# An audio tower's attention residual moved from VectorE to GpSimd, with the norm's scale multiplied in early

## The chip, the cores and the metric

The kernel runs on one core of a Trainium2 chip. The metric is the device time of one execution in microseconds (us); the median of three executions of the kernel before is 579.11 us (577.56 to 580.06).

## The reference

The input x is (64, 4, 256), all in float32: 64 batches, 4 features, 256 places. Three layers follow each other, with a residual sum after the second and the third:

```
h = tok(x)                        # 4 -> 64 features, 8 steps up and down with a 64x64 matrix, relu
h = h + attn(layernorm(h))        # gated linear attention as a scan over 256 places
h = h + ffn(layernorm(h))         # 8 experts of two 64x64 layers each, mixed by a softmax of the mean
```

The part that the change touches is the end of attn and its residual sum. Per place and batch, with `hs` the output of the scan after its denominator and output gate:

```
rms = sqrt(mean(out * out, axis=-1) + 1e-08)
return out / rms * norm_scale     # norm_scale: one number for each of the 64 features
...
h = h + that
```

The kernel doesn't divide by the denominator first. It keeps the undivided output HR and forms one factor RSL for rms and denominator together, so that the new h is HH + RSL * HR * out_scale, where out_scale is norm_scale times a constant, one number for each partition.

## The kernel before, in words

Features lie on partitions: 64 features of one half of a group's batches on partitions 0 to 63, of the other half on 64 to 127. The batches are worked on in 8 groups of 8 batches; a group's tiles are 128 partitions by 1024 columns, handled as two halves of 512 (index h). HH holds h for all groups and stays on chip.

The kernel is a software pipeline of ten turns, it = 0 to 9, written out by hand: every engine has its own function `turn`, and the order of calls in it is the order of that engine's queue. In one turn three groups are under work: the mixing layers of group `it` (`mix`, turns 0 to 7), the attention of group a = it - 1 (`att`, turns 1 to 8), and the end of attention with the residual sum and the second norm of group l = it - 2 (`late`, turns 2 to 9). Semaphores carry what one engine waits for from another; their counts are cumulative. After the turns comes the expert stage, which the change does not touch.

The steps around the change, in the order of a turn with mix, att and late (turns 2 to 7):

- ScalarE squares HR into SQL (line 619, semaphore `sqo_out`). TensorE takes the mean of it, VectorE adds the denominator's part into RSL (line 1421), ScalarE makes its inverse root by a logarithm (line 679) and an exponential (line 683, semaphore `rr_out`).
- GpSimd multiplies, RSL = HR * RSL (line 476, `y_out`), one instruction for each half.
- VectorE's queue at that place is: the relus of the mixing's layer 4, the evictions of scores 0 and 1 (line 1321, PSUM times the causal mask into AT), the running maxima 0 and 1 (line 1452, a scan of `decay0` and LI into M), the residual update (line 1472, HH = RSL * out_scale + HH, `h2_out`, two instructions), the evictions of scores 2 and 3, running maxima 2 and 3, and, later, the evictions of scores 4 and 5, two products and scans for the denominator, the relus of the mixing's layer 6 and more.
- TensorE's queue behind the mixing's layer 5 is: center (line 894) of both halves of HH, each behind its `h2_out`; scores 4 and 5 (line 918), behind the evictions of scores 2 and 3, since they use the same PSUM banks; the mixing's layer 6.
- ScalarE squares what center gave (line 705), and so on to the second norm's factor; VectorE writes the normalized XN2 = HH * RSL (line 1525).
- GpSimd has, beside the product: two products NN * M (line 484), two products EO * RS_FS (line 490), and four additions of XN2 into `feat` (line 496).

HR is written again by VectorE (line 1541) at the end of the turn, behind `y_out`. Turn 8 has att and late but no mix, turn 9 only late; in turn 9 VectorE does the product as well. A second, exact path (`plain`), which runs only if the decays are too wide for the fast one, is compiled in and skipped at run time.

Of the kernel before, what the change touches and what calls it, by code (L numbers as in the profile page):

```python
# [7 lines left out]
ALU = mybir.AluOpType  # L8
# [38 lines left out]
def build(nc, x, tok_in, tok_W2, tok_W4, Wq, bq, Wk, bk, Wv, bv,  # L47
          Wg, bg, input_bias, norm_scale, Wr, br, W1, b1, g1, be1, m1, v1, W2, b2, g2, be2, m2, v2, Wo, bo, out):
    with ExitStack() as ctx:
# [3 lines left out]
        def sem(name):  # L53
            return ctx.enter_context(nc.semaphore(name))
# [163 lines left out]
        def bn_cols(name):  # L218
# [42 lines left out]
        q = {n: sem("plain_" + n) for n in (  # L261
            "proj_mm", "f", "i", "o", "k", "q", "v", "softplus", "lf", "li", "m", "t1", "lf2", "lg",
            "fs", "is", "eu", "ik", "u", "nn", "nq", "hr_cleared")}
# [6 lines left out]
        def after(engine, semaphore, count):  # L270

            if not isinstance(count, int) or count > 0:
                engine.wait_ge(semaphore, count)

        range_max, range_mm, range_all, wide_ready = (sem(n) for n in ("range_max", "range_mm", "range_all", "wide_ready"))
        pick_ready = sem("pick_ready")
# [12 lines left out]
        def settle(engine, it, mix, att, late):  # L289

            if mix:
                engine.wait_ge(s["rs2_out"], 2 * it)
                engine.wait_ge(s["xn2_out"], 2 * it - 2)
            if att:
                engine.wait_ge(s["h1_a"], it)
                engine.wait_ge(s["h1_v"], it)
            if late:
                engine.wait_ge(s["hr_out"], 2 * it - 2)
# [103 lines left out]
        def _(pool):  # L402
# [42 lines left out]
            def att_plain(g):  # L445
                pool.wait_ge(q["m"], SB * g + SB)
                nc.gpsimd.tensor_tensor(rowsof(LF_UT[:, :]), rowsof(LF_UT[:, :]), M3[:, :, 0:T], ALU.add)\
                    .then_inc(q["t1"], 1)
                pool.wait_ge(q["t1"], g + 1)
                nc.gpsimd.tensor_tensor(rowsof(LF_UT[:, :]), rowsof(LF_UT[:, :]), M3[:, :, 1:MW], ALU.subtract)\  # L450
# [15 lines left out]

            def turn(it, att, late, plain=False):
                a, l = it - 1, it - 2
                gl = l - G if plain else l
                last_late = it == G + 1 and not plain  # L470
                if plain:
                    settle(pool, it, False, att, late)
                if late and not last_late:
                    for h in range(2):
                        pool.wait_ge(s["rr_out"], 2 * l + h + 1)
                        nc.gpsimd.tensor_tensor(RSL[:, hs(h)], HR[:, hs(h)], RSL[:, hs(h)], ALU.mult)\  # L476
                            .then_inc(s["y_out"], 1)
                if att and plain:
                    att_plain(a - G)
# [18 lines left out]

            turn(1, True, False)
            turn(2, True, True)  # L500
            for it in range(3, G + 1):
                turn(it, True, True)


            def plain_turn(it, mix, att, late, plain):
                if att or late:
                    turn(it, att, late, plain)

# [26 lines left out]
        def _(act):  # L535
# [41 lines left out]
            def att_plain(a, g):  # L577
# [18 lines left out]
                for h in range(2):  # L596
                    act.wait_ge(q["proj_mm"], 12 * g + 10 + h + 1)
                    nc.scalar.activation(V[:, hs(h)], QB[h][:, :], ACT.Identity, bias=col("bv")).then_inc(q["v"], 1)
                act.wait_ge(q["lf2"], g + 1)
                nc.scalar.activation(RS_FS[:, :], LF_UT[:, :], ACT.Exp).then_inc(q["fs"], 1)  # L600
# [650 lines left out]
        def _(dve):  # L1251
# [139 lines left out]
            def turn(it, mix, att, late, plain=False):  # L1391
# [66 lines left out]
                if last_late:  # L1458
# [7 lines left out]
                    for h in range(2):  # L1466
                        dve.wait_ge(s["rr_out"], 2 * l + h + 1)
                        nc.vector.tensor_tensor(RSL[:, hs(h)], HR[:, hs(h)], RSL[:, hs(h)], ALU.mult).then_inc(s["y_out"], 1)
                if late:
                    for h in range(2):  # L1470
                        dve.wait_ge(s["y_out"], 2 * l + h + 1)
                        nc.vector.scalar_tensor_tensor(out=hh(gl, h), in0=RSL[:, hs(h)], scalar=out_scale,
                                                       in1=hh(gl, h), op0=ALU.mult, op1=ALU.add)\
                            .then_inc(s["h2_out"], 1)
# [219 lines left out]
```

## Time and profile before

| | |
|---|---|
| median of three executions | 579.11 us |
| the profiled execution | 577.8 us |
| its span, first to last instruction | 575.9 us |
| busy: TensorE / VectorE / ScalarE / GpSimd | 531.2 / 426.3 / 365.6 / 143.1 us |
| mean granted TensorE clock | 0.976 |

The profile is of one execution. In its rows PE is TensorE's matmuls, PEld its weight loads, DVE is VectorE, ACT ScalarE, POOL GpSimd; a letter q behind an engine's name is its sequencer, and "issue" a stretch in which the engine waited for nothing that the profile shows. L12 is line 12 of the kernel. An instruction's start is when it was issued to its engine, so that a time in which it is held up counts as its duration. Instructions of one engine overlap by some hundredths of a microsecond. Busy matmul time is not time at TensorE's peak, as matmuls are pipelined.

### The profile page before, as it was taken

What the parts mean: (1) busy time and instruction counts of PE and PEld (TensorE: products, weight loads), DVE (VectorE), ACT (ScalarE), POOL (GpSimd) and SP (SyncE); (2) the same over time, 40 slices, a digit from 0 to 9 for tenths busy, and PEclk for the clock granted to TensorE, in tenths of its full rate; (3) what the DMA queues carried; (4) which work ended last, traced back from release to release, by engine and by line L of the source; (5) the groups of instructions that cost most, each with busy time, mean ns of one, the idle gap of its engine ahead of it and who ended that gap; (6) DMA issues with size and microseconds to landing.
All of it is one profiled execution on the core that took longest, in us unless ns stands there. A gap on an engine that the chain in (4) does not pass through costs nothing.

```text
span 575.9 us, 11816 instructions
## 1 busy us (share of the span) xinstructions
PE 531.2 (92%) x4698; PEld 238.8 (41%) x4698; DVE 426.3 (74%) x731; ACT 365.6 (63%) x639; POOL 143.1 (25%) x156
## 2 busy tenths in 40 slices
PE   6999879899899999999999998885999999999995
PEld 5544434344354354454454442341533333333331
DVE  6559768967977977977986975954268888666665
ACT  2577459659759759749849849957344554555551
POOL 9400301140250150160160160160013323312210
PEclk9999989999999999999999999989599999999998
DMA  3340000000000000000000000000001221221122
GB/s 72 82 96 1 7 16 1 2 22 2 1 22 2 1 22 2 2 22 1 1 1 2 2 1 1 0 1 7 2 1 21 38 38 19 38 33 24 19 38 38
DMA packets 41145, 10.04 MB, mean 17 GB/s; under 512 B 39669, under 2 KB 39837, under 8 KB 41085
## 3 DMA queue, kind: packets, MB, share of 16 engines
q1 hardware_dynamic: 39941, 8.32, 8.0%
q0 software_dynamic: 768, 0.69, 0.6%
q8 instruction: 40, 0.66, 0.5%
q10 hardware_dynamic: 376, 0.21, 0.2%
q14 instruction: 20, 0.16, 0.1%
HBM read 4.62 MB, written 4.59 MB: 16 GB/s over the span
## 4 chain that ended last, share of the span: by engine, by line
PE 57%; DVE 28%; issue 6%; ACT 5%; SPq 2%; DMA 1%; DVEq 0%; POOL 0%; ACTq 0%; POOLq 0%
PE TB L971 9%; PE QB L1202 9%; PE TB L979 5%; PE TB L839 5%; DVE AT L1321 4%; PE QB L979 4%; DVE U L1302 4%; PE QB L894 3%; PE QB L901 3%; PE TB L949 3%; PE QB L874 2%; ACT LF_UT L656 2%; DVE V L1514 2%; DVE NN L1506 2%; DVE IK L1487 2%
## 5 line engine op out<-in xcount | busy, mean ns | idle before, releaser
L839 PE MATMUL TB<-U,w2T 64*64 64x512 f32 x896 | 149.1, 599 | 13.1 <-DVE U L1302 12.6
L551 ACT ACTIVATE U<-TB 128x512 f32<-128x512 f32 x144 | 81.3, 597 | 68.5 <-PE TB L821 68.2
L772 ACT ACTIVATE E<-TB,bn_t 128x512 f32<-128x512 f32 x112 | 70.9, 684 | 69.6 <-PE TB L971 69.6
L1302 DVE TENSOR_SCALAR U<-TB 128x512 f32<-128x512 f32 x112 | 73.0, 683 | 18.2 <-PE TB L821 18.1
L821 PE MATMUL TB<-X,w_in 42*64 42x512 bf16 x512 | 74.3, 381 | 3.9 <-DMA X<-x_parts_by_row 2.7
L971 PE MATMUL TB<-XN,fw 64*64 64x512 f32 x512 | 71.3, 612 | 3.7 <-issue 3.3
L839 PEld LDWEIGHTS TB<-U,w2T 64*64 64x64 f32 x896 | 48.6, 133 | 56.1 <-DVE U L1302 19.7
L874 PE MATMUL QB<-XC_IS,wproj 64*64 64x512 f32 x384 | 61.0, 604 | 2.9 <-ACT LI L665 2.7
L1202 PE MATMUL QB<-E,fwo 64*64 64x512 f32 x224 | 58.0, 590 | 0.8 <-DVE E L1632 0.8
L1202 PE MATMUL QB<-E,fwo_sw 64*64 64x512 f32 x224 | 57.3, 590 | 0.0
L1632 DVE SCALAR_TENSOR_TENSOR E<-QB,t_neg,AT 128x512 f32<-128x512 f32 x54 | 38.0, 746 | 21.8 <-PE QB L979 21.8
L476 POOL TENSOR_TENSOR RSL<-HR,RSL 128x512 f32<-128x512 f32 x14 | 17.6, 1280 | 145.2 <-ACT RSL L683 145.2
L1632 DVE SCALAR_TENSOR_TENSOR E<-TB,t_neg,AT 128x512 f32<-128x512 f32 x56 | 39.4, 745 | 15.0 <-PE TB L979 15.0
L484 POOL TENSOR_TENSOR IK<-NN,M 128x512 f32<-128x512 f32 x16 | 20.0, 1274 | 118.9 <-DVE NN L1506 118.9
L531 POOL TENSOR_TENSOR XC_IS<-XC_IS,HR 128x512 f32<-128x512 f32 x15 | 19.2, 1283 | 102.1 <-DVE XC_IS L1640 102.1
L979 PE MATMUL TB<-E,fw 64*64 64x512 f32 x296 | 42.2, 617 | 0.3 <-ACT H L567 0.2
L821 PEld LDWEIGHTS TB<-X,w_in 42*64 42x64 bf16 x512 | 23.3, 106 | 34.5 <-issue 26.9
L971 PEld LDWEIGHTS TB<-XN,fw 64*64 64x64 f32 x512 | 20.0, 135 | 38.2 <-ACT E L772 23.0
L1321 DVE TENSOR_TENSOR AT<-QB,causal 128x384 f32<-128x384 f32 x64 | 32.5, 548 | 1.9 <-PE QB L918 1.3
L874 PEld LDWEIGHTS QB<-XC_IS,wproj 64*64 64x64 f32 x384 | 18.8, 131 | 31.9 <-ACT LI L665 10.0
L1202 PEld LDWEIGHTS QB<-E,fwo 64*64 64x64 f32 x224 | 16.9, 133 | 32.2 <-issue 24.8
L918 PEld LDWEIGHTS QB<-Q,K 64*128 64x128 f32 x256 | 21.6, 186 | 19.7 <-issue 10.7
(252 smaller groups left out, 960.7 us busy)
## 6 DMA issues: line engine op xcount, KB each, us to landing
result<-V SPq DMA_DIRECT2D x64, 64.0 KB, 1.8
X<-x_parts_by_row SPq DMA_DIRECT2D x45, 48.0 KB
XN<-in_ffn_v SPq DMA_DIRECT2D x2, 256.0 KB, 4.8
XN<-in_ffn_g SPq DMA_DIRECT2D x2, 256.0 KB, 7.7
x_parts_by_row<-XN SPq DMA_DIRECT2D x3, 112.0 KB, 3.0
fw<-in_ffn_W POOLq DMA_DIRECT2D x2, 128.0 KB, 3.9
XN<-in_x SPq DMA_DIRECT2D x1, 224.0 KB, 2.8
X<-x_parts_by_row ACTq DMA_DIRECT2D x3, 48.0 KB
```

Of the source, the lines that this page charges most:

```text
L551: nc.scalar.activation(U3[:, 2 * j:2 * j + 2, 1:T + 1], rowsof(TB[j][:, :]), ACT.Relu)\
L772: nc.scalar.activation(H1[i % 2][:, k, :], TB[k][:, :], ACT.Relu, bias=bn_t[:, 0, p:p + 1]).then_inc(b["h1"], 1)
L821: mm = pe.matmul(TB[j][half[out_half], :], w_in[D * r:D * r + KA, 0, :], XB[D * r:D * r + KA, buf, 512 * j:512 * j + 512], start=(k == 0), ...
L839: pe.matmul(TB[j][half[r ^ (j in SWAPPED[k, late])], :], w2T[half[r], D * r:D * r + D], U3[half[r], 2 * j:2 * j + 2, 2 * down:2 * down + T ...
L874: mm = pe.matmul(bank[half[r ^ h], :], wproj[half[r], PROJ[p], :], XC_IS[half[r], hs(h)], start=True, stop=True)
L918: mm = pe.matmul(bank[:, T * c:T * c + w], K[half[k], f:f + C], Q[half[k], f:f + w], start=True, stop=True)
L971: mm = pe.matmul(banks[k][half[e], :], fw1[half[r], t % EP, D * e:D * e + D], XN2[half[r], HC * F:HC * F + HC], start=True, stop=True)
L979: mm = pe.matmul(banks[k][half[e ^ k], :], fw2[half[e], t % EP, D * e:D * e + D], hidden[half[e], k, :], start=True, stop=True)
L1202: mm = pe.matmul(QB[r][half[k], :], (fwo, fwo_sw)[k][half[r], p, :], src[half[r], k, :], start=(p == 0), stop=(p == EP - 1))
L1302: nc.vector.tensor_scalar(U3[:, 2 * j:2 * j + 2, 1:T + 1], rowsof(TB[j][:, :]), 0.0, None, ALU.max)\
L1321: nc.vector.tensor_tensor(AT[:, SB * (bb % 2) + bb // 2, :], QB[SCORE_BANK[bb]][:, 0:3 * C], causal[:, :], ALU.mult)\
L1632: nc.vector.scalar_tensor_tensor(out=rowsof(v[:, k, :]), in0=rowsof(bank[k] if bank else v[:, k, :]), scalar=t2_neg[:, k, t % EP:t % EP + ...
```

## The change

In turns 2 to 7 (mix, att and late) the residual update leaves VectorE. GpSimd multiplies HR by out_scale in place as soon as ScalarE has squared it, multiplies by RSL as before, and then adds the result to HH. In turns 8 and 9 and on the exact path everything stays. The semaphore `t1` of the exact path is folded into `lf2`, to make room for `hr_scaled`.

```
+        hr_scaled = sem("hr_scaled")
...
-            def turn(it, att, late, plain=False):
+            def turn(it, mix, att, late, plain=False):
...
+                if late and mix and not plain:
+                    for h in range(2):
+                        pool.wait_ge(s["sqo_out"], 2 * l + h + 1)
+                        nc.gpsimd.tensor_scalar(HR[:, hs(h)], HR[:, hs(h)], out_scale, None, ALU.mult)\
+                            .then_inc(hr_scaled, 1)
                 if late and not last_late:
                     for h in range(2):
+                        if mix and not plain:
+                            pool.wait_ge(hr_scaled, 2 * l + h + 1)
                         pool.wait_ge(s["rr_out"], 2 * l + h + 1)
                         nc.gpsimd.tensor_tensor(RSL[:, hs(h)], HR[:, hs(h)], RSL[:, hs(h)], ALU.mult)\
                             .then_inc(s["y_out"], 1)
+                if late and mix and not plain:
+                    for h in range(2):
+                        pool.wait_ge(s["y_out"], 2 * l + h + 1)
+                        nc.gpsimd.tensor_tensor(hh(l, h), RSL[:, hs(h)], hh(l, h), ALU.add).then_inc(s["h2_out"], 1)
...
@@ VectorE's turn
-                if late:
+                if late and (plain or not mix):
                     for h in range(2):
                         dve.wait_ge(s["y_out"], 2 * l + h + 1)
                         nc.vector.scalar_tensor_tensor(out=hh(gl, h), in0=RSL[:, hs(h)], scalar=out_scale,
```

## Rows read from the trace of the kernel before

**Rows 1.** The page: TensorE's busy time and the granted clock in 40 slices.
```profile
PE 531.2 (92%) x4698; PEld 238.8 (41%) x4698; DVE 426.3 (74%) x731; ACT 365.6 (63%) x639; POOL 143.1 (25%) x156
...
PEclk9999989999999999999999999989599999999998
```

**Rows 2.** Timeline of GpSimd: start, length, engine, line, operation, operands, count.
```profile
98.18 2.52 POOL L476 TENSOR_TENSOR RSL<-HR,RSL 128x512 f32<-128x512 f32 x2 [29.43 <-ACT RSL L683]
...
252.25 3.79 POOL L496 TENSOR_TENSOR feat<-feat,XN 128x256 f32<-128x256 f32 x4
...
318.78 2.53 POOL L476 TENSOR_TENSOR RSL<-HR,RSL 128x512 f32<-128x512 f32 x2 [19.07 <-ACT RSL L683]
```

**Rows 3.** Chain that ended last, turn 5: start, length, engine and line.
```profile
235.24 0.66 DVE HH L1472
...
236.03 1.74 PE QB L894 x8
237.77 0.90 PE QB L918 x8
...
238.75 1.02 DVE AT L1321 x2
...
248.38 0.79 DVE V_UT L1518 x4
```

**Rows 4.** Timeline of VectorE in turn 5.
```profile
223.24 2.34 DVE L1415 TENSOR_TENSOR_SCAN NC_<-reset,LF_UT 128x512 f32<-128x512 f32 x2 [1.51 <-ACT LF_UT L660]
...
233.98 1.26 DVE L1452 TENSOR_TENSOR_SCAN M<-decay,LI 128x256 f32<-128x256 f32 x2
235.16 1.39 DVE L1472 SCALAR_TENSOR_TENSOR HH<-RSL,col,HH 128x512 f32<-128x512 f32 x2
236.47 1.01 DVE L1321 TENSOR_TENSOR AT<-QB,causal 128x384 f32<-128x384 f32 x2
237.40 1.26 DVE L1452 TENSOR_TENSOR_SCAN M<-decay,LI 128x256 f32<-128x256 f32 x2
```

**Rows 5.** Timeline of TensorE's weight loads in turn 5.
```profile
236.66 0.22 PEld L894 LDWEIGHTS QB<-HH,center_mat 64*64 64x64 f32 x4 [0.44 <-issue]
237.70 0.73 PEld L918 LDWEIGHTS QB<-Q,K 64*128 64x128 f32 x8 [0.81 <-DVE AT L1321]
```

**Rows 6.** Timeline of ScalarE, turn 5 and the start of turn 6.
```profile
230.74 1.13 ACT L683 ACTIVATE RSL<-RSL 128x512 f32<-128x512 f32 x2
...
257.85 1.15 ACT L619 ACTIVATE SQL<-HR 128x512 f32<-128x512 f32 x2
```

**Rows 7.** Timeline of GpSimd in turn 5, the two products one by one.
```profile
231.43 1.28 POOL L476 TENSOR_TENSOR RSL<-HR,RSL 128x512 f32<-128x512 f32 x1 [19.07 <-ACT RSL L683]
...
232.66 1.28 POOL L476 TENSOR_TENSOR RSL<-HR,RSL 128x512 f32<-128x512 f32 x1
```

**Rows 8.** Timelines of VectorE and GpSimd: first scans of turns 2, 7, 8.
```profile
100.74 0.68 DVE L1452 TENSOR_TENSOR_SCAN M<-decay,LI 128x256 f32<-128x256 f32 x1
...
321.33 0.68 DVE L1452 TENSOR_TENSOR_SCAN M<-decay,LI 128x256 f32<-128x256 f32 x1
...
362.90 1.27 POOL L476 TENSOR_TENSOR RSL<-HR,RSL 128x512 f32<-128x512 f32 x1
...
363.28 1.44 DVE L1452 TENSOR_TENSOR_SCAN M<-decay,LI 128x256 f32<-128x256 f32 x1
```

**Rows 9.** Timelines of GpSimd and VectorE around 250 us, one by one.
```profile
249.33 1.28 POOL L490 TENSOR_TENSOR EO<-EO,RS_FS 128x512 f32<-128x512 f32 x1 [1.79 <-DVE V_UT L1518]
...
250.28 0.88 DVE L1525 TENSOR_TENSOR XN<-HH,RSL 128x512 f32<-128x512 f32 x1
...
250.56 1.73 POOL L490 TENSOR_TENSOR EO<-EO,RS_FS 128x512 f32<-128x512 f32 x1
...
251.08 1.76 DVE L1525 TENSOR_TENSOR XN<-HH,RSL 128x512 f32<-128x512 f32 x1
```

**Rows 10.** The page's costliest groups: an addition on GpSimd in the expert stage.
```profile
L531 POOL TENSOR_TENSOR XC_IS<-XC_IS,HR 128x512 f32<-128x512 f32 x15 | 19.2, 1283 | 102.1 <-DVE XC_IS L1640 102.1
```

More of the change, by code:

```diff
@@ L261, in build @@
         q = {n: sem("plain_" + n) for n in (
-            "proj_mm", "f", "i", "o", "k", "q", "v", "softplus", "lf", "li", "m", "t1", "lf2", "lg",
+            "proj_mm", "f", "i", "o", "k", "q", "v", "softplus", "lf", "li", "m", "lf2", "lg",
             "fs", "is", "eu", "ik", "u", "nn", "nq", "hr_cleared")}
@@ L447, in att_plain @@
                 nc.gpsimd.tensor_tensor(rowsof(LF_UT[:, :]), rowsof(LF_UT[:, :]), M3[:, :, 0:T], ALU.add)\
-                    .then_inc(q["t1"], 1)
-                pool.wait_ge(q["t1"], g + 1)
+                    .then_inc(q["lf2"], 1)
+                pool.wait_ge(q["lf2"], 2 * g + 1)
                 nc.gpsimd.tensor_tensor(rowsof(LF_UT[:, :]), rowsof(LF_UT[:, :]), M3[:, :, 1:MW], ALU.subtract)\
@@ L497, in turn @@
                             .then_inc(s["feat_out"], 1)
[L499 to L502, printed above, removed]
+            turn(1, True, True, False)
+            for it in range(2, G):
+                turn(it, True, True, True)
+            turn(G, False, True, True)
             def plain_turn(it, mix, att, late, plain):
                 if att or late:
-                    turn(it, att, late, plain)
+                    turn(it, mix, att, late, plain)
             def clear_feat():
@@ L598, in att_plain @@
                     nc.scalar.activation(V[:, hs(h)], QB[h][:, :], ACT.Identity, bias=col("bv")).then_inc(q["v"], 1)
-                act.wait_ge(q["lf2"], g + 1)
+                act.wait_ge(q["lf2"], 2 * g + 2)
                 nc.scalar.activation(RS_FS[:, :], LF_UT[:, :], ACT.Exp).then_inc(q["fs"], 1)
```

## The prediction

> **What bounds the kernel now.** I read the page's busy shares first: TensorE is busy 92% of the span and at full clock [rows 1], which says little here, since its matmuls overlap; the chain of waits says more. The changed code runs in turns 2 to 7 (six of the pipeline's ten turns). They repeat closely: the two GpSimd products of the six turns begin from 98.18 to 318.78 us [rows 2], and from turn 5 on at distances of (318.78 - 231.43) / 2 = 43.7 us [rows 2, 7], so one turn read closely serves for all. I take turn 5, about 215 to 258 us. In its chain of waits [rows 3] the reader is to see that the end goes through the very step that is moved: the residual update on VectorE (0.66 us on the chain), then the eight center matmuls that read its result (1.74 us), then the eight score matmuls behind them in TensorE's queue (0.90 us), and then VectorE's evictions of these scores at 238.75 us. From there the chain stays on VectorE without a pause that counts up to 248.38 + 0.79 = 249.17 us, where TensorE's transposes take over. So a delay at 238.75 us is a delay of the turn, and VectorE, TensorE and the residual update take turns at being waited for.
>
> **What goes.** VectorE loses its two scalar_tensor_tensor in each of six turns: they begin at 235.16 us and the next eviction begins at 236.47 us [rows 4], so 1.31 us per turn, 7.9 us in all, leave VectorE's queue. That is not gained on the end by itself. The score evictions at 238.75 us wait for matmuls that stand in TensorE's queue behind the center of the second half, which waits for the second half's update. VectorE's update ends at 235.16 + 1.39 = 236.55 us; TensorE's weight load for that half follows at 236.66 us, 0.11 us later, and the scores' load at 237.70 us [rows 5]. From the update's end to the eviction it is 238.75 - 236.55 = 2.20 us. So I ask when GpSimd finishes the second half, and what VectorE does meanwhile.
>
> **What comes, early.** Two tensor_scalar on GpSimd scale HR once ScalarE has squared it. The squares run from 257.85 to 259.00 us for the next turn [rows 6]; GpSimd has ended its feature additions at 252.25 + 3.79 = 256.04 us [rows 2] and has nothing to do until the product, which it waited 19.07 us for [rows 7]. This operation isn't in the trace. A GpSimd operation with two inputs of this size takes 1.28 us [rows 7, 10]; from nothing to twice that each (5.1 us in all) it is hidden by the idle 19 us minus the 3 us until the squares are done. I take 0 on the path; without that cover it would be 2.6 us a turn. The added waits on hr_scaled are for work done over ten microseconds before, and only the product is queued behind them.
>
> **What comes, late.** GpSimd's queue is now product 0, product 1, addition 0, addition 1. Product 0 begins at 231.43 us, 0.06 us behind ScalarE's exponential (two from 230.74 us, 1.13 us together [rows 6]), which doesn't move, since ScalarE's work before it isn't touched. Product 1 begins at 232.66 us and ends at 233.94 us [rows 7]. An addition on GpSimd of the same size takes 1.28 us as well [rows 10]. With nothing in the way addition 0 would run from 233.90 to 235.18 us and addition 1 from 235.13 to 236.41 us: 0.14 us ahead of VectorE's 236.55 us.
>
> Something is in the way. At 233.98 us VectorE begins two scans (M from decay and LI), and at 237.40 us two more [rows 4]; until now GpSimd's products had just ended by then. In all six turns the first scan begins 2.55 to 2.56 us behind the first product (98.18 and 100.74, 318.78 and 321.33 [rows 2, 8]), so the additions always fall on the scans. What that costs the trace shows in two places. At 250 us the XN products of VectorE meet GpSimd's EO products [rows 9]: XN 0, issued at 250.28, ends at 251.16, 0.55 us after EO 0 has ended (250.61); EO 1, issued at 250.56, takes 1.73 us instead of 1.28 and ends at 252.29, 1.13 us after XN 0; XN 1 takes 1.76 us, where an operation of VectorE of this size takes 0.7 (half of the update's 1.39 us [rows 4]), and ends at 252.84, again 0.55 us after EO 1. They run one after the other. In turn 8 the scan itself meets the product [rows 8]: issued at 363.28 us, it takes 1.44 us instead of 0.68 us as in turns 2 and 7 and ends at 364.72 us, 0.55 us after the product (362.90 + 1.27 = 364.17). So a scan and a two-input GpSimd operation take turns.
>
> The Trainium skill, "SBUF — State Buffer", section "SBUF: two separate sides", states the rule: VectorE and GpSimd share a port pair, a VectorE operation with two SBUF inputs or a GpSimd operation that comes first holds it for its whole length, and the other fully blocks. The trace agrees, by the 1.44 us scan and the pair at 250 us. With the rule the sum is the one below; without it, it is that of the rival without blocking.
>
> Worked out for turn 5. Case A, addition 0 is issued at 233.90 us and gets in ahead of the scan of 233.98 us: addition 0 ends 235.18, scan 0 at 235.18 + 0.55 = 235.73, addition 1 at 235.73 + 1.13 = 236.86, scan 1 at 237.41 us. The next score evictions then begin at 237.35 us instead of 236.47 and end at 238.36 instead of 237.48; the scans behind them end at 239.54. TensorE's score matmuls wait for these evictions too: their load comes at 238.36 + 0.1 to 0.22 us, 238.5 to 238.6 instead of 237.70, and the evictions of 238.75 us at 239.5 to 239.6 us: +0.8 to 0.9 us. Case B, the scan gets in first: scan 0 ends 234.66, addition 0 at 235.79, scan 1 at 236.34, addition 1 at 236.34 + 1.13 = 237.47 us. That is 0.92 us behind VectorE's 236.55; center, scores and evictions follow by the 2.20 us above, to 239.67 us: +0.9 us. So it doesn't matter who comes first: the 1.31 us freed on VectorE are eaten by waiting for GpSimd (A) or for TensorE (B). Nothing later in the turn gives it back, because VectorE is on the chain without a pause from there.
>
> I take +0.85 us a turn: six turns give +5.1 us. Bounds for a turn, from the rows: -0.14 us (no blocking at all), and +1.4 us (case B with a further scan, 0.55 us, let in ahead of addition 1). The total goes from -0.8 to +8.4 us.
>
> Against the profiled execution of 577.8 us (span 575.9 us and 1.9 us around it) the sum is 582.9 us. The median of the runs shown, 579.1 us, lies 1.3 us above that execution, so for a median I give 584.2 us.
>
> **The rivals.** *No blocking* (the additions and the scans run side by side). For it: the products on GpSimd keep their 1.28 us [rows 7] beside VectorE's work of 231 to 234 us, which reads PSUM. Against it: the rows at 250 and 363 us, with just these kinds of operands. Addition 1 ends 0.14 us earlier; the freed VectorE waits for the scores. 6 x -0.14 = -0.8 us: 578.3 us, no change. This is also the rival that doesn't end slower. *VectorE's relief counts in full*: if the gate at 238.75 us were VectorE's own queue, 6 x 1.31 = 7.9 us would be won: 571.2 us. For it: VectorE waited last at 223.24 us, 1.51 us for ScalarE [rows 4], before the gate. Against it: the chain goes through TensorE just there, and the update's end on GpSimd comes at most 0.14 us earlier. *More blocking*: the additions fall behind a further scan, +1.4 us a turn, 587.5 us; for it that a waiting scan gets in at each change of hands, against it that between the two pairs of scans two evictions (1.01 us) with one SBUF input leave the way free. *The scale comes late*: if the scaling of HR took over 8 us a half, the products would wait for it and each turn be longer by what is over; the longest of this size on GpSimd in the rows takes 1.73 us, blocked [rows 9]. *It doesn't do what it says*: in turns 2 to 7 all conditions hold, so no.
>
> **Chances.** Forecast (+0.8 to +0.9 us a turn) 0.67; more blocking 0.08; no blocking 0.14; half of the cost hidden by slack that I don't see, +0.4 us a turn or 2.4 us in all, 0.06; relief counts at least in part 0.05. A measurement of this kernel can tell about 0.5%, 2.9 us, from no change. Faster by over 0.5%: 0.05; within: 0.14 + 0.06 = 0.20; slower: 0.67 + 0.08 = 0.75. The range for 8 in 10 is 578.2 to 587.0 us: it reaches from no blocking to nearly the bound of more blocking. The forecast's own range is 582.5 to 586 us.
>
> **What would show it.** In the profile after: the second addition ends at 5.4 to 6.1 us behind the start of product 0, not 5.0; one or both of the first two M scans take 1.2 to 1.8 us instead of 0.67, or the additions 1.7 instead of 1.28; the turns are 44.5 us apart, not 43.7; VectorE's busy time falls by less than 6 x 1.39 = 8.3 us, the updates' own, since the scans' blocked time counts as busy; the scalings take 1.3 us or less each and nobody waits for them. I would be wrong if scans and additions overlap and keep their lengths (then no change), or if the score evictions at 238.75 us move forward by more than 0.14 us against the exponential on ScalarE (then a gain).

## The result and the profile after

The changed kernel takes 585.63 us (median of four executions, 584.59 to 587.99) against 579.59 us for the kernel before: the ratio is 1.0116, with a 95% interval of 1.0075 to 1.0156. A second measurement on another occasion (kernel `after_again` below) gave 586.23 against 579.20 us, 1.0128 (1.0107 to 1.0150). So the change costs 6 to 7 us. The prediction said 584.2 us, slower, range 578.2 to 587.0.

The page of the kernel after, engine by engine, answers to [rows 1]:

```profile
PE 533.2 (92%) x4698; PEld 238.7 (41%) x4698; DVE 428.6 (74%) x719; ACT 365.7 (63%) x639; POOL 181.7 (31%) x180
```

VectorE (DVE) has 12 instructions less, which took 6 x 1.39 = 8.3 us, and is yet busy for 2.3 us more. Time in which an issued instruction is held up counts as busy, so this one line already says that something blocks it.

In the kernel after, line numbers are 12 higher from ScalarE's part on. The chain of waits in turn 5, start, length, engine and line, answers to [rows 3]:

```profile
238.16 0.53 ACT RSL L695
...
238.73 0.10 issue
238.83 0.42 POOL RSL L484
...
241.34 3.34 POOL HH L489 x2
244.68 0.14 issue
244.82 1.08 PE QB L906 x4
245.90 0.90 PE QB L930 x8
...
246.88 1.02 DVE AT L1333 x2
```

Where VectorE's update stood, GpSimd (POOL) now stands with 3.34 us, and the rest of the chain is as it was: center, scores, eviction. The timeline of GpSimd, answers to [rows 2, 7]:

```profile
103.30 2.52 POOL L484 TENSOR_TENSOR RSL<-HR,RSL 128x512 f32<-128x512 f32 x2 [20.83 <-ACT RSL L695]
...
238.83 2.52 POOL L484 TENSOR_TENSOR RSL<-HR,RSL 128x512 f32<-128x512 f32 x2 [13.49 <-ACT RSL L695]
...
241.31 1.75 POOL L489 TENSOR_TENSOR HH<-RSL,HH 128x512 f32<-128x512 f32 x1
...
243.02 1.66 POOL L489 TENSOR_TENSOR HH<-RSL,HH 128x512 f32<-128x512 f32 x1
...
371.37 2.51 POOL L484 TENSOR_TENSOR RSL<-HR,RSL 128x512 f32<-128x512 f32 x2 [18.28 <-ACT RSL L695]
```

And VectorE's at the same place, answers to [rows 4]:

```profile
241.32 0.68 DVE L1464 TENSOR_TENSOR_SCAN M<-decay,LI 128x256 f32<-128x256 f32 x1
...
241.91 1.70 DVE L1464 TENSOR_TENSOR_SCAN M<-decay,LI 128x256 f32<-128x256 f32 x1
...
243.53 0.99 DVE L1333 TENSOR_TENSOR AT<-QB,causal 128x384 f32<-128x384 f32 x2
244.44 1.36 DVE L1464 TENSOR_TENSOR_SCAN M<-decay,LI 128x256 f32<-128x256 f32 x2
246.88 1.02 DVE L1333 TENSOR_TENSOR AT<-QB,causal 128x384 f32<-128x384 f32 x2 [1.07 <-PE QB L930]
```

The reader is to see how the two engines take turns. Addition 0 is issued at 241.31 us, scan 0 at 241.32; the scan keeps its 0.68 us, the addition takes 1.75 instead of 1.28 and ends at 243.06. Scan 1, issued at 241.91, takes 1.70 us and ends 0.55 us behind it. Addition 1 takes 1.66 us and ends at 244.68, 5.85 us behind the start of product 0; VectorE's own update used to end 5.12 us behind it. VectorE is through with its scans at 245.80 and then waits 1.07 us for the scores that stand behind the center of the second half. Their eviction begins 8.05 us behind product 0 instead of 238.75 - 231.43 = 7.32: +0.73 us.

Where the span's 582.7 - 575.9 = 6.8 us lie, by the starts of GpSimd's first NN * M product (62.02 before, 65.72 after), of the product of turn 2 (98.18, 103.30) and of that of turn 8 (361.67, 371.37):

| stretch | before | after | difference |
|---|---|---|---|
| to the first NN * M product | 62.02 | 65.72 | +3.70 |
| from there to the product of turn 2 | 36.16 | 37.58 | +1.42 |
| to the product of turn 8, six turns | 263.49 | 268.07 | +4.58 |
| to the end | 214.2 | 211.3 | -2.9 |

The steady turns are 44.47 us apart instead of 43.68: +0.79 us each. The first and the last stretch hold none of the changed instructions, and yet they differ. At the end the granted clock differs: its mean over 45 us around the start of the expert stage was 0.81 before and 0.85 after (rows of busy times by stretch: the stretch, its length, busy times of the engines, then the clock, DMA share and GB/s; first before, then after):

```profile
385.00:430.00 45.00, 39.22 (x254) 17.29 (x253) 18.54 (x37) 23.55 (x40) 2.95 (x4) 0.81 0.01 3
```
```profile
394.00:439.00 45.00, 39.23 (x272) 17.98 (x268) 19.71 (x40) 25.00 (x42) 4.13 (x5) 0.85 0.01 3
```

Of the first stretch's 3.70 us, 2.57 are there when the first matmuls on x begin, and they go back to one instruction at the start of the program. VectorE's first cast of x and GpSimd's memset of fw, and the first matmuls on x, in the kernel before and in the one after:

```profile
2.73 0.93 DVE L1263 CAST XN<-XN 128x64 bf16<-128x64 f32 x1 [0.50 <-DMA XN<-in_x]
...
3.55 0.57 POOL L411 MEMSET fw<- 128x512 f32 x1
...
10.24 0.63 PE L821 MATMUL TB<-X,w_in 42*64 42x512 bf16 x8 [2.72 <-DMA X<-x_parts_by_row]
```
```profile
2.59 3.47 DVE L1275 CAST XN<-XN 128x64 bf16<-128x64 f32 x1 [0.36 <-DMA XN<-in_x]
...
3.56 0.52 POOL L412 MEMSET fw<- 128x512 f32 x1
...
12.81 1.07 PE L833 MATMUL TB<-X,w_in 42*64 42x512 bf16 x8 [4.25 <-DMA X<-x_parts_by_row]
```

The same cast takes 0.93 us in one and 3.47 us in the other. It is issued while GpSimd fills X, and GpSimd's memsets follow one another without a gap until about 6.0 us. Before, the cast ends as the second X memset does; after, it gets in at no boundary between memsets until the last of the full-height ones. The parts of x are then stored, loaded and multiplied 2.57 us later. The other 1.13 us lie behind the first matmul: from it to the NN * M product it is 51.78 us before and 52.91 us after. Over the first 60 us the mean granted clock was 1.00 before and 0.94 after, that is, none and 6.8 us at half speed; the other profiles have 0.91 to 0.97 and 53.2 to 54.3 us there.

The late cast is no chance of one execution: in all eight profiles of kernels with the scaling on GpSimd (after, after_again, scale_only, psum_after, scale_later, order_after, split, split2) the cast takes 3.34 to 3.48 us and the first NN * M product begins at 65.72 to 67.10 us (mean 66.4); in all five without it (before, add_only, add_wait, psum_before, order_before) it takes 0.92 to 1.07 us and the product begins at 62.02 to 64.54 us (mean 63.5). So a program that differs only in what it does from 79 us on is 2.9 us later by then. Some of that is the clock again: at half speed were 6.8 us of this stretch in seven of the eight and 10.2 us in the eighth, and none to 6.8 us in the five. TensorE had idled for 4.0 to 4.5 us before the matmuls in the eight and for at most 2.8 us in the five. The kernel `start_gap` below tests whether it is the memsets that hold the cast up.

The last stretch is 211.5 to 216.8 us without the scaling (mean 214.1) and 211.1 to 216.8 with it (mean 212.6). It goes by the clock: by the clock records of all fourteen profiles it is 211.1 to 212.0 us where the longest half-speed stretch around the start of the expert stage was 10.2 us long (after, after_again, add_wait, psum_after, order_after, split, split2, start_gap), 214.0 to 214.3 us with 17.1 us (before, scale_only, add_only, psum_before) and 216.8 us with 23.9 us (scale_later, order_before).

### The profile page after: what moved, and what is told of

Its sections match the earlier page's. It is cut to its first block, busy times and chain, and to the rows that moved or that the text cites. A ratio compares the mean times of both kernels' runs of the same rounds, so it can differ in the third digit from the quotient of the medians.

```text
span 582.7 us, 11840 instructions
## 1 busy us (share of the span) xinstructions
PE 533.2 (92%) x4698; PEld 238.7 (41%) x4698; DVE 428.6 (74%) x719; ACT 365.7 (63%) x639; POOL 181.7 (31%) x180
## 3 DMA queue, kind: packets, MB, share of 16 engines
HBM read 4.62 MB, written 4.59 MB: 16 GB/s over the span
## 4 chain that ended last, share of the span: by engine, by line
PE 57%; DVE 18%; ACT 13%; POOL 5%; issue 4%; DMA 1%; ACTq 0%; DVEq 0%; POOLq 0%
PE QB L1214 9%; PE TB L983 9%; PE TB L851 8%; PE TB L991 5%; PE QB L991 4%; POOL HH L489 3%; PE TB L961 3%; DVE AT L1333 3%; PE QB L906 3%; PE QB L913 3%; PE QB L886 2%; PE TB L833 2%; ACT LF_UT L668 2%; DVE V L1526 2%; ACT L674 2%
## 5 line engine op out<-in xcount | busy, mean ns | idle before, releaser
L983 PEld LDWEIGHTS TB<-XN,fw 64*64 64x64 f32 x512 | 19.8, 133 | 37.6 <-ACT E L784 23.0
L906 PE MATMUL QB<-HH,center_mat 64*64 64x512 f32 x128 | 25.0, 605 | 8.6 <-POOL HH L489 5.9
```

Source lines behind the costliest of these rows:

```text
L906: mm = pe.matmul(bank[half[r ^ h], :], center_mat[half[r], D * r:D * r + D], src[half[r], :], start=True, stop=True)
L983: mm = pe.matmul(banks[k][half[e], :], fw1[half[r], t % EP, D * e:D * e + D], XN2[half[r], HC * F:HC * F + HC], start=True, stop=True)
```

## Experiments

"Turns apart" below is the distance of the HR * RSL products of turns 4 and 5. It repeats within 0.02 us in a kernel, while totals spread by a per cent with the clock. Theories: **L**, a GpSimd operation and a VectorE operation with two SBUF inputs take turns, and that is the whole cost of a turn; against it **Q** (four GpSimd instructions in a row are too slow by themselves), **W** (the scaling and its wait cost in each turn), **S** (VectorE's queue is the bound). Ratios are to the kernel before, with their 95% intervals.

| kernel | turns apart | median us | ratio |
|---|---|---|---|
| before | 43.68 | 579.20 to 580.30 | 1 |
| the change | 44.47 | 586.23 | 1.0128 (1.0107 to 1.0150) |
| scale_only | 43.56 | 580.74 | 1.0029 (1.0003 to 1.0055) |
| add_only | 44.33 | 583.84 | 1.0074 (1.0034 to 1.0114) |
| add_wait | 44.48 | 582.46 | 1.0086 (1.0053 to 1.0119) |
| psum_before | 43.67 | 578.12 | 0.9981 (0.9956 to 1.0007) |
| psum_after | 43.62 | 579.95 | 1.0013 (0.9990 to 1.0037) |
| scale_later | 44.47 | 586.80 | 1.0110 (1.0067 to 1.0153) |
| order_after | 43.99 | 583.34 | 1.0066 (1.0034 to 1.0099) |
| order_before | 43.48 | 582.16 | 1.0024 (1.0001 to 1.0047) |
| split | 43.28 | 578.76 | 0.9999 (0.9971 to 1.0026) |
| split2 | 42.97 | 576.71 | 0.9968 (0.9954 to 0.9982) |
| start_gap | 44.48 | 583.15 | 1.0056 (1.0036 to 1.0077) |

**scale_only**, one half of the change: the additions go back to VectorE.

```
# GpSimd: the two additions are taken out; VectorE, at its old place:
+ dve.wait_ge(s["y_out"], 2 * l + h + 1)
+ nc.vector.tensor_tensor(hh(gl, h), RSL[:, hs(h)], hh(gl, h), ALU.add).then_inc(s["h2_out"], 1)
```

> GpSimd scales HR early and multiplies; the addition to the residual stays on VectorE at its old place, as a tensor_tensor. Theory L (additions and M scans take turns on a shared port, the scaling costs only in turn 2 where it meets VectorE's folding of the weights): turns 3 to 7 stay 43.7 us apart (up to 43.8 for the added wait), from the first NN*M product to the first HR*RSL product of turn 2 it is 36.8 to 37.6 us, not 36.2; total +0.6 to +1.8 us on the kernel before. Rival W (the added scaling and its wait cost in every turn): turns 44.0 us apart or more, total above +2.5 us.

Turns are 43.56 us apart, and it is 37.80 us from the NN * M product to the product of turn 2; the total is +1.3 us. W falls: in the steady turns the scaling costs nothing, they are even 0.12 us shorter, as VectorE's pair of plain additions takes 1.27 us where its pair of updates took 1.39. The stretch into turn 2 was longer than the 37.6 us expected. This kernel has the late start too; the turns give back 0.7 us of it.

**add_only**, the other half: no scaling, the additions on GpSimd. The norm's scale is left out in turns 2 to 7.

> The additions on GpSimd as in the change, the scaling by the norm's scale left out in turns 2 to 7. Theory L: turns 44.4 us apart, the second addition ends 5.8 us behind the first product's start, turn 2 without the extra before its product (36.2 us from the first NN*M product), total +4.0 to +4.7 us on the kernel before. Rival W: turns at most 44.1 us apart and a total of at most +2.5 us, since half of the cost was the scaling's.

Turns are 44.33 us apart (44.4 expected), the total is +4.4 us. So the additions alone carry most of the cost of the turns. But it is 0.65 us a turn and not 0.79, the second addition ends 5.36 us behind the first product and not the 5.8 us expected, and the lengths are others than with the change; GpSimd and VectorE:

```profile
239.17 1.27 POOL L481 TENSOR_TENSOR HH<-RSL,HH 128x512 f32<-128x512 f32 x1
...
239.17 2.88 POOL L481 TENSOR_TENSOR HH<-RSL,HH 128x512 f32<-128x512 f32 x2
...
239.25 1.74 DVE L1456 TENSOR_TENSOR_SCAN M<-decay,LI 128x256 f32<-128x256 f32 x1
...
244.68 1.02 DVE L1325 TENSOR_TENSOR AT<-QB,causal 128x384 f32<-128x384 f32 x2
```

Here addition 0 came in ahead of scan 0, which was held up to 1.74 us: case A of the prediction, where the change shows case B. VectorE doesn't wait before the evictions of 244.68 us (no bracket stands behind the line): its own queue, with the blocked scans in it, comes last, 0.10 us behind TensorE's scores, which end at 243.66 + 0.92 = 244.58 us. With the change the scalings are long done by then, so the only difference on GpSimd's queue just ahead of the product is the wait for `hr_scaled`.

**add_wait**, the same with one more wait ahead of each product, on a semaphore that has long come (the scale is left out here too).

```
+                        if mix and not plain:
+                            pool.wait_ge(s["sqo_out"], 2 * l + h + 1)
                         pool.wait_ge(s["rr_out"], 2 * l + h + 1)
```

> The additions on GpSimd, no scaling (left out in turns 2 to 7), but one more wait ahead of each product, on a semaphore that has long come. It tells what the change's added wait is worth. Theory V: the wait delays the first product by 0.07 us behind ScalarE's exponential, the M scan then gets in ahead of the first addition (scan 0.68 us, additions 3.37 us together) and the turns are 44.47 us apart as with the change. Rival: the wait is free, the addition still comes first (additions 2.88 us together) and the turns stay 44.33 us apart.

```profile
234.45 2.52 POOL L478 TENSOR_TENSOR RSL<-HR,RSL 128x512 f32<-128x512 f32 x2 [19.13 <-ACT RSL L689]
236.92 3.38 POOL L483 TENSOR_TENSOR HH<-RSL,HH 128x512 f32<-128x512 f32 x2
```
```profile
236.94 2.29 DVE L1458 TENSOR_TENSOR_SCAN M<-decay,LI 128x256 f32<-128x256 f32 x2
```

Theory V holds: a wait that is already met moved the product by some 0.07 us, the scan (0.02 us behind the addition's issue, where it was 0.08) got in first, and the turns are 44.48 us apart. The total, +3.3 us at the median, is less than the turns' 4.8 us; its interval (+3.1 to +6.9 us) holds both.

**psum_before** and **psum_after**: the two first scans of each turn read a bank of PSUM in place of decay0 (M is another one then), in the kernel before and in the changed one.

```
- nc.vector.tensor_tensor_scan(MR[:, r], decay0[:, n, :], LI[:, r], 0.0, ALU.add, ALU.max)
+ nc.vector.tensor_tensor_scan(MR[:, r], QB[0][:, 0:T] if n < 2 else decay0[:, n, :], LI[:, r], 0.0, ALU.add, ALU.max)
```

> The kernel before with the first two M scans of each turn reading a score bank in PSUM in place of decay0 (their result is another one). A control for the next kernel: turns 43.6 to 43.8 us apart.

> The changed kernel with the same edit, so that the first two scans have only one SBUF input. Theory L: nothing blocks any more, scans 0.67 us and additions 1.28 us, second addition ends 5.0 us behind the first product's start, turns 43.6 to 43.8 us apart, within 0.15 us of the control; total +0.5 to +2 us on the control, all of it in turn 2. Rival Q (four GpSimd instructions in a row end too late by themselves, whatever VectorE reads): turns stay 0.7 to 0.8 us longer than the control's, total +5 to +6 us.

Additions and scans of psum_after in turn 5:

```profile
240.22 2.50 POOL L489 TENSOR_TENSOR HH<-RSL,HH 128x512 f32<-128x512 f32 x2
```
```profile
240.23 1.25 DVE L1466 TENSOR_TENSOR_SCAN M<-QB,LI 128x256 f32<-128x256 f32 x2
...
244.93 1.02 DVE L1333 TENSOR_TENSOR AT<-QB,causal 128x384 f32<-128x384 f32 x2 [1.08 <-PE QB L930]
```

They start within 0.01 us of each other and both keep their full pace. (The third scan, which reads decay0 from SBUF, meets the end of addition 1 and takes 0.96 us.) Turns are 43.62 us apart against 43.67 in the control, and the total is 1.8 us above the control, within the 0.5 to 2 us expected, though not from where it was expected alone: the late start is in it beside turn 2. Q falls: GpSimd's four instructions in a row are fast enough. What costs is the second SBUF input of the scan beside it. This is the run that settles the turns.

**scale_later**: the change, with the scaling of turn 2 alone held back.

```
+                    if it == 2:
+                        pool.wait_ge(s["xn_out"], 2 * a + 2)
```

> The change, with the two scalings of turn 2 alone held back until VectorE has written XC_IS in that turn, behind its folding of the weights. Theory L: VectorE's t_neg, XN and fw products take their old 0.17, 1.23 and 1.29 us again and the stretch from HR to the next relu is 0.66 us shorter than with the change; the turns stay 44.5 us apart; total 0.6 to 1.4 us below the change. Rival C (what turn 2 cost was only the granted clock, which fell for a longer stretch by chance): these lengths stay as with the change, or they go back and the total doesn't move.

VectorE's t_neg and fw products in turn 2, with the kernel before, with the change, and with scale_later; of the change also the two scalings:

```profile
75.75 0.17 DVE L1572 TENSOR_SCALAR t_neg<-t_pos 128x8 f32<-128x8 f32 x1
...
77.09 1.29 DVE L1579 TENSOR_TENSOR fw<-fw,XN 128x512 f32<-128x512 f32 x2
```
```profile
79.20 1.57 POOL L477 TENSOR_SCALAR HR<-HR,col 128x512 f32<-128x512 f32 x1 [6.75 <-ACT SQL L631]
...
80.77 1.69 POOL L477 TENSOR_SCALAR HR<-HR,col 128x512 f32<-128x512 f32 x1
...
79.45 0.46 DVE L1584 TENSOR_SCALAR t_neg<-t_pos 128x8 f32<-128x8 f32 x1
...
81.07 1.66 DVE L1591 TENSOR_TENSOR fw<-fw,XN 128x512 f32<-128x512 f32 x2
```
```profile
80.42 0.17 DVE L1586 TENSOR_SCALAR t_neg<-t_pos 128x8 f32<-128x8 f32 x1
...
81.76 1.29 DVE L1593 TENSOR_TENSOR fw<-fw,XN 128x512 f32<-128x512 f32 x2
```

VectorE reaches its next relu 17.14 us behind the NN * M product before, 17.80 with the change, 17.13 with scale_later: the meeting costs VectorE 0.66 us, once. It is not a meeting for the whole length, as in the case of the additions: beside scaling 0 (79.20 to 80.77 us) t_neg took 0.46 us in place of 0.17 and the first fw product 1.06 in place of some 0.65. The second half of the expectation missed: the total did not go down (586.80 us at the median, ratio 1.0110 where the change had 1.0116 and 1.0128), and the stretch to the product of turn 2 was 37.39 us. That is what rival C said. This run cannot settle it: its interval, 1.0067 to 1.0153, is wider than the 0.6 to 1.4 us looked for. The profiles of all kernels together can, once they are sorted by the clock. TensorE idles in this stretch, for 4.3 us, and for 4.9 us where the scaling meets the folding, and its clock then falls to half. The change and the kernel before, 14 us around it (PEclk is the third number from the end):

```profile
80.00:94.00 14.00, 9.75 (x74) 4.63 (x78) 8.63 (x16) 6.38 (x15) 2.47 (x2) 0.76 0.00 0
```
```profile
76.00:90.00 14.00, 10.10 (x82) 4.75 (x86) 8.28 (x17) 7.40 (x16) 0.00 (x0) 0.88 0.00 0
```

By the clock records the half-speed stretch there was 3.4 us long in four profiles (before, split, add_wait, start_gap) and 6.8 us in the others. With the long one the stretch to turn 2's product was 36.7 to 37.4 us in the five kernels where no scaling meets the folding (mean 37.20), and 37.6 to 38.1 in the five where it does (mean 37.84): 0.64 us for the meeting, as VectorE's queue says. With the short one it was 35.8 to 36.3 us in the three without the meeting and 37.25 in start_gap, the one with it: there the meeting costs about 1.2 us, by this one profile. So it costs 0.6 to 1.2 us on the path. Five of six profiles with the meeting had the long stretch and five of eight without: too few to say that it makes it likelier.

**order_after** and **order_before**: VectorE evicts the scores 0 to 3 first and then runs all four scans.

```
                     scores(a, range(0, 2))
-                    running_max(range(0, 2))
+                    if not (late and mix):
+                        running_max(range(0, 2))
...
-                    running_max(range(2, 4))
+                    running_max(range(0 if late and mix else 2, 4))
```

> The change, with VectorE's queue reordered in turns 2 to 7: the evictions of scores 0 to 3 first, which read PSUM, and then the four M scans. The first addition then runs beside evictions. Theory L: addition 0 takes 1.28 us, scan 0 waits some 0.3 us for it, addition 1 ends 5.4 to 5.5 us behind the first product's start, turns 44.0 to 44.1 us apart. Rival S (VectorE's queue is the bound and the scans' blocked time is what counts, not the end of addition 1): turns 43.0 to 43.3 us apart, since VectorE has 1.3 us less to do and is blocked for only 0.3 us before the scans.

> The same reordering in the kernel before (evictions 0 and 1, residual update, evictions 2 and 3, four scans). TensorE gets the update 1.2 us earlier, but VectorE reaches scores 4 and 5 no earlier. Theory L and the chain: turns 43.6 to 43.8 us apart, no change. A rival by which TensorE's center is the bound of the kernel before: turns up to 0.5 us shorter.

GpSimd and VectorE in order_after:

```profile
240.85 2.90 POOL L489 TENSOR_TENSOR HH<-RSL,HH 128x512 f32<-128x512 f32 x2
```
```profile
241.79 3.67 DVE L1464 TENSOR_TENSOR_SCAN M<-decay,LI 128x256 f32<-128x256 f32 x4
245.96 1.02 DVE L1333 TENSOR_TENSOR AT<-QB,causal 128x384 f32<-128x384 f32 x2 [0.49 <-PE QB L930]
```

Turns are 43.99 us apart, as theory L has it (44.0 to 44.1), and addition 1 ends 2.47 + 2.90 = 5.37 us behind the product. S falls here: VectorE is relieved of 1.3 us and blocked for 1.2 us (the four scans take 3.67 us, in split2 2.43), more than was expected, and yet it waits 0.49 us for the scores, so the turn follows the end of addition 1. From that end to the eviction it is 2.20 us here, 2.20 with the change (5.85 and 8.05 us behind the product) and 2.20 in psum_after (4.99 and 7.19), the 2.20 us of the kernel before. In add_only, where VectorE waits for nothing, it is 2.63 us. In the kernel before the same order gave 43.48 us (43.6 to 43.8 expected), up to turn 5. The distances behind turns 6 and 7 were then 44.66 and 43.90 us, with the granted clock at 0.91 over 20 us of turn 6, where it is 1.00 in the kernel before, and the ratio came out at 1.0024 (1.0001 to 1.0047), 1.4 us higher than without:

```profile
280.00:300.00 20.00, 17.97 (x148) 7.90 (x142) 18.84 (x33) 11.19 (x23) 7.19 (x7) 0.91 0.00 1
```

That reordering was expected to change nothing; why the clock fell there was not tried.

**split** and **split2**: the evictions of scores 0 to 3 first, then half 0 of the update on GpSimd, half 1 on VectorE, then the scans; turn 2's scaling held back. In split2 both halves are scaled early, and each has its own semaphore.

```
# GpSimd
+                    nc.gpsimd.tensor_tensor(hh(l, 0), RSL[:, hs(0)], hh(l, 0), ALU.add).then_inc(h2[0], 1)
# VectorE, behind scores(a, range(2, 4))
+                    dve.wait_ge(s["y_out"], 2 * l + 2)
+                    nc.vector.tensor_tensor(hh(gl, 1), RSL[:, hs(1)], hh(gl, 1), ALU.add).then_inc(h2[1], 1)
```

> The evictions of scores 0 to 3 first; the first half's residual update on GpSimd (scaled early), the second half's on VectorE behind the evictions, then the four scans; the scaling of turn 2 held back. Theory L: addition 0 ends at product 0 + 3.8 us, the update of half 1 at + 4.4 us instead of the 5.1 us of the kernel before, VectorE has 0.65 us less to do and is blocked for 0.2 to 0.3 us: turns 43.1 to 43.3 us apart, total 2 to 4 us below the kernel before. Rival Q (any addition on GpSimd costs more than it frees): turns 43.7 us or more.

> As the split before (first half's addition on GpSimd, second half's on VectorE behind the evictions of scores 0 to 3, then the four scans), but both halves are scaled early, so that VectorE's part is a plain tensor_tensor, and each half has its own semaphore, so that VectorE needn't wait for GpSimd's addition before it issues. By theory L the addition 0 still ends 3.8 us behind product 0 and VectorE's half at +4.3 to +4.4 us instead of +4.62, scores 4 and 5 are evicted from +6.6 to +6.7 us instead of +6.89: turns 43.0 to 43.1 us apart, total 3 to 5 us below the kernel before. Rival Q (what GpSimd adds is lost again elsewhere in the turn): turns 43.3 us apart as with the split.

GpSimd and VectorE of split2 in turn 5, whose product 0 begins at 234.78 us:

```profile
237.26 1.27 POOL L491 TENSOR_TENSOR HH<-RSL,HH 128x512 f32<-128x512 f32 x1
```
```profile
238.19 0.89 DVE L1494 TENSOR_TENSOR HH<-RSL,HH 128x512 f32<-128x512 f32 x1
239.01 2.43 DVE L1466 TENSOR_TENSOR_SCAN M<-decay,LI 128x256 f32<-128x256 f32 x4
241.36 0.99 DVE L1335 TENSOR_TENSOR AT<-QB,causal 128x384 f32<-128x384 f32 x2
```

VectorE's half ends 4.30 us behind product 0 and the scores are evicted from 6.58 us on, as expected (in split, where it stands behind a wait for GpSimd's addition, it ends 4.62 us behind it, not 4.4). The turns are 43.28 us apart with split and 42.97 with split2, 0.7 us less than before; 0.2 of this is the order alone, by order_before. Split's total (-1.5 us at the median) cannot be told from none, split2's can: 576.71 against 579.20 us, 0.9968 (0.9954 to 0.9982). Both gain less than expected (2 to 4 and 3 to 5 us): they have the late start too, with a cast of 3.35 and 3.46 us and the first NN * M product at 67.10 and 66.34 us. Split2 beats both kernels; it moves one addition to where GpSimd and VectorE meet only at its end (VectorE's half takes 0.89 us), instead of two to where they meet in full. Split2 with the wait of start_gap was not run.

**after_again**: the change once more.

> The change once more, beside the two others on one chip. Theory L: turns 44.47 us apart; total +4.5 to +7 us on the kernel before, the difference between executions coming from stretches at half the clock and from the start. A rival by which the 6 us were of this one execution: total within 3 us of the kernel before.

Turns are 44.47 us apart and the total is +7.0 us, at the upper end of what was expected.

**start_gap**: the change, with GpSimd's memsets from fw on held back until VectorE's first cast is through.

```
+            pool.wait_ge(x_split, 1)
             nc.gpsimd.memset(fw2[:, :, :], 0.0).then_inc(w_cleared, 1)
```

> The change, with one wait ahead of GpSimd's memset of fw2 in the program's start: its memsets from there on wait until VectorE's first cast of x (XN, 128 x 64, bf16 from f32) is done. In all eight profiles of kernels that hold GpSimd's scaling, that cast is issued at 2.6 to 2.7 us and takes 3.3 to 3.5 us, beside a chain of memsets on GpSimd that runs until about 6 us; in all five without the scaling it takes 0.9 to 1.1 us. The first NN * M product then starts at 65.7 to 67.1 us (mean 66.4) in place of 62.0 to 64.5 (mean 63.5). Theory P (the cast is held up by the chain of memsets, and that delay reaches the turns): the cast takes at most 1.1 us, the first mixing matmuls start at about 10 us in place of 12.8 to 13.1, the first NN * M product at 62 to 64.6 us; the turns stay 44.47 us apart; the total is 2 to 3 us less than with the change, so about 3.5 to 5 us above the kernel before, a ratio of 1.006 to 1.009. Rival (the cast is slow for another reason, its transfer or its code): it stays at 3.3 to 3.5 us and the first product at 65.7 to 67.1. Second rival (the cast is held up, but something else sets the first turn): the cast is short and the first product is still at 65.7 us or later, with the total at +6 to +7 us.

```profile
2.69 0.96 DVE L1276 CAST XN<-XN 128x64 bf16<-128x64 f32 x1 [0.47 <-DMA XN<-in_x]
...
3.72 0.52 POOL L413 MEMSET fw<- 128x512 f32 x1
...
10.08 0.63 PE L834 MATMUL TB<-X,w_in 42*64 42x512 bf16 x8 [1.62 <-DMA X<-x_parts_by_row]
...
64.06 2.50 POOL L497 TENSOR_TENSOR IK<-NN,M 128x512 f32<-128x512 f32 x2 [43.58 <-DVE NN L1519]
```

Theory P holds in each step: with the gap the cast takes 0.96 us, for 0.16 us of GpSimd's time; the first matmuls and the first product are where they are in the kernels without the scaling, the turns are still 44.48 us apart, and the total is +3.3 us on the kernel before in place of +6 to +7, a little under the range expected. Its first 60 us had a mean clock of 0.97, between the 1.00 of the kernel before and the 0.94 of the change. The rivals fall: the cast is not slow by itself, and what it loses does reach the turns. About half of the change's cost was here, in a stretch that holds none of its instructions.

## Why the prediction was right, and where it was not

- *The path* (update, center, scores, eviction at 238.75 us) holds: the chain after goes the same way with GpSimd in VectorE's place, and with the change, in order_after and in psum_after the eviction follows the end of the second half's update by the 2.20 us that the prediction took.
- *What VectorE loses is not gained*: it holds. It waited 1.07 us before that eviction instead of taking it early.
- *Additions and scans take turns*: shown, by psum_after against psum_before. The rule of the Trainium skill on the shared port pair ("SBUF — State Buffer", section "SBUF: two separate sides") agrees in both directions: the scan with two SBUF inputs blocks and is blocked, the one with a PSUM input runs beside. For the scaling the measurement differs from it: two products of VectorE with both inputs in SBUF were issued while a scaling ran and ended before a wait for its whole length would let them, the XN product of 79.83 us beside scaling 0 (79.20 to 80.77 us) in its usual 1.21 us, the first fw product of 81.07 us at 82.13 us, ahead of the end of scaling 1 (82.46 us).
- *It doesn't matter who comes first*: this missed by a little. Case B came with the change (+0.79 us a turn), case A without the added wait (+0.65 us), against +0.9 and +0.8 to 0.9 worked out. Case B's addition 1 ended 5.85 us behind product 0, not 6.04: the scans stayed where they were while the product slid back by 0.07 us, and each addition ended 1.07 us behind the scan that held it, not 1.13. In case A it is VectorE's queue that comes last, where the prediction had TensorE's scores. The term of +5.1 us for six turns measured 4.58 us.
- *Product 0 does not move*: it did, by 0.07 us: it begins 0.76 us behind the first exponential's start (238.07 and 238.83 us) where it was 0.69. The added wait was costed at nothing since its event had long come; add_wait shows it delays, and that it decides who gets in first.
- *The scaling is free*: wrong in turn 2. The step read GpSimd's idle time in turn 5 and asked only whether GpSimd had room, not whom the scaling would block; in turn 2 VectorE folds the weights at that time, and 0.6 to 1.2 us are lost on the path. In the other five turns it is free (scale_only). Its length, 1.57 us, lay above the 1.28 of the row and the 1.3 named as a sign, and within the bound.
- *A step that the prediction lacked*: the start of the program. It was taken as unchanged, since no instruction there is. The cast of x lost its place to the memsets, and 2.3 us (the mean of 66.4 against start_gap's 64.06) to 2.9 us (66.4 against 63.5) came of it, the clock's part in them. Why the scaling in the program decides who gets in at 2.6 us stays open: it is not the time of issue, as the cast is issued at 2.58 to 2.71 us in the eight kernels with it and at 2.58 to 2.73 in the five without; nothing else was tried.
- *The sum*: forecast +5.1 us, all in the turns. Measured: 4.58 in the turns, about 0.65 to 1.2 in turn 2 and 2.3 to 2.9 at the start, together 7.5 to 8.7; the totals say 6 to 7. The 1 to 2 us between are missing in the same way elsewhere: psum_after has start and meeting (some 3.5 us) and is 1.8 us above its control; scale_only should be at +2.8 and is at +1.3. The last stretch, 1.5 us shorter in the mean with the scaling, is of that size. It goes by the length of the half-speed stretch there, which was 10.2 us in seven of the nine profiles with the scaling and in one of the five without; whether the scaling, or the late start, makes it shorter is not shown. The forecast fell near the result because two terms were missing, one was a little too large and the end gave some back: the time was right partly by luck, its working only in the turns.
- *VectorE's busy time falls*: said to fall by less than 8.3 us; it rose by 2.3.

## What to carry to other kernels

Before moving an elementwise operation from VectorE to GpSimd, list what VectorE runs at that very time and count its SBUF inputs: beside an instruction with a PSUM input the move is free, beside one with two SBUF inputs each pays for the other, and a relief on VectorE is worth nothing while the moved step ends later on the chain; moving only the half that fits, with the scans put behind the evictions (split2), turned 7 us lost into 2.5 us won. Read this in every turn where the code runs, the first one with its setup work too. And when a total moves by more than the changed stretch, compare the stretches that were not changed as well: a long unbroken row of memsets on GpSimd at the start can hold up a short VectorE instruction that everything waits for, and one wait (start_gap) brings that time back.

## What the runs showed of the hardware

A wait on a semaphore that had long been reached delayed the GpSimd instruction behind it by 0.07 us and changed, in all six turns, which of two engines got in first. A VectorE cast of 128 x 64 elements, 0.93 us beside one memset, was held up for 3.47 us by GpSimd memsets in a row: it did not get in when the one that ran ended (3.6 us), but when the row ended (6.0 us). A GpSimd tensor_scalar with a scalar for each partition took 1.57 us for 128 x 512 float32, more than a tensor_tensor on the same engine (1.28 us), and held VectorE up by 0.3 to 0.4 us only. Behind idle times of much the same length the stretch at half the TensorE clock differed from profile to profile (3.4 or 6.8 us in turn 2; 10.2, 17.1 or 23.9 us at the expert stage), and the last stretch of the kernel took 211 to 217 us with it, where distances of turns repeat within 0.02 us.
